# A decoder layer pipelined over five engines: a loop of one unit on every engine with single buffers, and one GpSimd root for both tiles

### Which function is being tuned?

```python
x = x + attn(layernorm(x))            # causal, RoPE on q and k, head size 64, then W_out
x = x + xattn(layernorm(x), ctx, ctx) # head size 8, biases bq bk bv bo
x = x + ffn(layernorm(x))             # x @ sign(W).T * scale + bias, clipped to +-100
```

### Which lines change?

The body of the loop is one unit instead of two, and TensorE runs that loop as well: the first seven and the last six steps are written out and the 25 between them are looped. The orders of the work on all engines and of the psum slots are new, and the last stage is 6 instead of 7. `xnT_hi` and `xnT_lo` have one buffer; the part that the v projection needs later is copied aside by a transfer into `xv`. `q_cos` and `k_cos` have one buffer each, and GpSimd writes the rotated values tile by tile (eight additions of 512 columns in a unit instead of four of 1,024) into `q_rot` and `k_rot`. GpSimd computes the root for the first layernorm for both tiles at once, on two columns. Waits inside the loop compare with a number that depends on the loop's register. The diff, cut to its core:

```diff
@@ -33,9 +33,7 @@
 def decoder_layer(nc, x, ctx_t, w_q, w_k, w_v_in, w_o, c_wq, c_wk, c_wv, c_wo, c_bq, c_bk, c_bv,
                   c_bo, f_w, f_scale, f_bias, ident_in, mask_in, rope_in, group_in, out):
     NT = x.shape[0] // P
-    LAST_STAGE = 7
-    LAST_STEP = NT // 2 - 2 + LAST_STAGE
-    LOOP_FROM, LOOP_TO = (LAST_STAGE + 2) // 2 * 2, NT // 2 - 2
+    LAST_STAGE = 6
 
     with ExitStack() as ctx:
         def sb(name, shape, dt=F32):
...
         rstd = [two(f"rstd{i}_", [P, 1]) for i in range(3)]
+
+        mv_x = sb("mv_x", [P, 2, 2])
+        veps_x, rstd_x = sb("veps_x", [P, 2]), sb("rstd_x", [P, 2])
         xn = [two(f"xn{i}_", [P, D]) for i in range(3)]
         xnT = two("xnT", [P, P])
 
-        xnT_hi = two("xnT_hi", [P, 2 * P], F32R)
-        xnT_lo = two("xnT_lo", [P, 2 * P], F32R)
-
+        xnT_split = sb("xnT_split", [P, 2, 2 * P], F32R)
+        xnT_hi, xnT_lo = xnT_split[:, 0, :], xnT_split[:, 1, :]
+        xv = two("xv", [P, 2, P], F32R)
 
         q_sin, q_swap, k_sin, k_swap = (two(n, [P, F]) for n in ("q_sin", "q_swap", "k_sin", "k_swap"))
-        q_cos = [two(f"q_cos{i}_", [P, F]) for i in range(2)]
-        k_cos = [two(f"k_cos{i}_", [P, F]) for i in range(2)]
+        q_cos, q_rot, k_cos, k_rot = (two(n, [P, F]) for n in ("q_cos", "q_rot", "k_cos", "k_rot"))
...
-        def run(eng, body):
-            for s in range(-1, LOOP_FROM):
+        def run(eng, body, last):
+
+            for s in range(-1, last):
                 body(Step(2 * s))
-            with eng.Fori(2 * LOOP_FROM, 2 * LOOP_TO - 1, 4) as s:
+            with eng.Fori(2 * last, NT - 3, 2) as s:
                 body(Step(s, 0, True))
-                body(Step(s, 2, True))
-            for s in range(LOOP_TO, LAST_STEP + 1):
+            for s in range(NT // 2 - 1, NT // 2 - 1 + last):
                 body(Step(2 * s))
...
+        V_A, Q0, SCORES_A, Q1, SCORES_B = range(5)
+        in_slot0 = [(2, 0, a_v), (1, 1, d_q0sin), (2, 0, d_sub), (1, 1, d_q1), (2, 1, d_sub)]
+        ATTEND_A, C_ATTEND_A, PROBS_T_B, ATTEND_B, V_B, C_ATTEND_B, PROBS_T_A = range(7)
+        in_slot1 = [(3, 0, a_oT), (4, 0, a_coT), (3, 1, a_pT), (3, 1, a_oT), (2, 1, a_v), (4, 1, a_coT),
+                    (2, 0, a_pT)]
+        C_SCORES_B, C_PROBS_T_A, K0, C_SCORES_A, C_PROBS_T_B, K1 = range(6)
...
+                if a2.exists():
+                    sp.sem_inc(s_to_xv)
+                    sp.dma_start(xv[a2.par][:].bitcast(F32), xnT_split[:, :, own(a2)].bitcast(F32)).then_inc(x_moved[a2.par], 16)
...
-            def projection_t(psum, of, half, t):
-
-                hi_x, lo_x = xnT_hi[t.upar], xnT_lo[t.upar]
+            def projection_t(psum, of, half):
+
                 for i in range(PAIRS // 2):
                     pair, cols = (PAIRS // 2) * half + i, psum[:, i * 2 * P:(i + 1) * 2 * P]
                     hi, lo = (w[of][:, pair * P:(pair + 1) * P] for w in (w_hi, w_lo))
-                    mm(cols, hi, hi_x[:], start=True, stop=False)
-                    mm(cols, hi, lo_x[:], start=False, stop=False)
-                    last = mm(cols, lo, hi_x[:], start=False, stop=True)
+                    mm(cols, hi, xnT_hi, start=True, stop=False)
+                    mm(cols, hi, xnT_lo, start=False, stop=False)
+                    last = mm(cols, lo, xnT_hi, start=False, stop=True)
                 return last
 
             def projection(psum, t):
-                hi_x, lo_x = xnT_hi[t.upar][:, own(t)], xnT_lo[t.upar][:, own(t)]
+                hi_x, lo_x = xv[t.par][:, 0, :], xv[t.par][:, 1, :]
                 for cols, hi, lo in zip(halves(psum), halves(w_hi[2]), halves(w_lo[2])):
...
-                                q, k = q_cos[part][t.upar], k_cos[part][t.upar]
+                                q, k = q_rot[part], k_rot[part]
...
+                if b6.exists():
+                    pe.wait_ge(*read_out(in_bank1, FFN_B, s))
+                    if not b6.exists(2):
+                        pe.wait_ge(rest_split, 1)
+                    if not b6.looped:
+                        pe.wait_ge(a_x2T, b6.n + 1)
+                    mm(ffn_psum_b[:, 0:D], x2nT[b6.par][:], fw[:], start=True, stop=True).then_inc(t_ffn, 1)
+                if b4.exists():
+                    pe.wait_ge(*read_out(in_slot2, C_SCORES_B, s))
+                    pe.wait_ge(a_cq, b4.n + 1)
+                    cross_scores(c_scores_psum_b, b4).then_inc(t_cs, 1)
+                if a3.exists():
+                    pe.wait_ge(*read_out(in_slot1, ATTEND_A, s))
...
-            for s in range(-1, LAST_STEP + 1):
-                step(Step(2 * s, 0, LOOP_FROM <= s < LOOP_TO))
...
+            run(pe, step, 6)
...
+                    if b2.exists(2):
+                        dve.wait_ge(g_k0, b2.through - 2)
+                    if not b2.exists(2):
                         dve.wait_ge(rope_ready, 1)
-                    times(k_cos[0][b1.upar], k0_psum, rope_c).then_inc(d_k0, 2)
-                if b4.exists():
...
+            def of(a, t):
+
+                return a[:].rearrange("p (i t c) -> p i t c", t=2, c=P)[:, :, t.par, :]
 
...
+            def root_x(t):
+                tt(veps_x[:], mv_x[:, :, 1], eps[:].broadcast_to([P, 2]), ALU.add).then_inc(g_veps[0], 2)
+                pool.wait_ge(g_veps[0], t.n + 1)
+                tt(rstd_x[:], veps_x[:], neg_half[:].broadcast_to([P, 2]), ALU.pow).then_inc(g_rstd[0], 2)
...
+                if a2.exists():
+                    pool.wait_ge(q0_swapped, SWAPS // 2 * a2.through)
+                    if not a2.looped:
+                        if a2.exists(2):
+                            pool.wait_ge(t_s, a2.n - 1)
+                    tt(of(q_rot[0], a2), of(q_cos[0], a2), of(q_swap[0], a2), ALU.add).then_inc(g_q0, 1)
...
                 if b0.exists():
                     if not b0.looped:
                         pool.wait_ge(d_mv[0], b0.n + 1)
-                    root(b0, 0)
+                    root_x(b0)
```

More of the change, by code:

```diff
@@ L145, in decoder_layer @@
         ctx_loaded = [sem(f"ctx_loaded{i}") for i in range(2)]
+        x_moved = [sem(f"x_moved{i}") for i in range(2)]
         y_stored = [sem(f"y_stored{i}") for i in range(2)]
@@ L320, in step @@
             def step(s):
[L321 to L331, removed]
-                if b4.exists():
-                    sp.sem_inc(s_to_res)
-                    sp.dma_start(x_res[b4.par][:], x[bass.ds(b4.n * P, P), :]).then_inc(res_loaded[b4.par], 16)
+                a0, b0, a2, b2, a3, b3 = (s.tile(*at) for at in ((0, 0), (0, 1), (2, 0), (2, 1), (3, 0), (3, 1),))
+                a6, b6 = (s.tile(*at) for at in ((6, 0), (6, 1),))
                 if a0.exists() and a0.exists(2):
@@ new lines, in step @@
+                if b4.exists():
[4 more added lines that the diff above has]
+                    pe.wait_ge(*read_out(in_slot1, ATTEND_A, s))
+                    pe.wait_ge(a_pT, a3.n + 1)
+                    pe.sem_inc(t_to_o)
+                    attend(attend_psum_a, a3).then_inc(t_o, 1)
+                if b5.exists():
+                    pe.wait_ge(*read_out(in_bank1, C_OUT_B, s))
+                    if not b5.looped:
+                        pe.wait_ge(a_coT, b5.n + 1)
+                    mm(c_out_psum_b[:, 0:D], coT[b5.par][:], cwo[:], start=True, stop=True).then_inc(t_cout, 1)
@@ new lines, in step @@
+                if a2.exists():
+                    pe.wait_ge(*read_out(in_slot0, V_A, s))
+                    if not a2.looped:
+                        pe.wait_ge(x_moved[a2.par], a2.landed)
+                    if not a2.exists(2):
+                        pe.wait_ge(w_split, 3)
+                    projection(v_psum_a, a2).then_inc(t_v, 1)
+                if a3.exists():
+                    if not a3.looped:
+                        pe.wait_ge(*read_out(in_bank0, OUT_A, s))
+                    if not a3.exists(2):
+                        pe.wait_ge(rest_in, ALL_REST)
+                    pe.wait_ge(a_oT, a3.n + 1)
+                    out_proj(out_psum_a, a3).then_inc(t_out, 1)
@@ new lines, in step @@
+                if a4.exists():
+                    pe.wait_ge(*read_out(in_slot2, C_PROBS_T_A, s))
+                    pe.wait_ge(g_cprobs, a4.n + 1)
+                    transposes(c_probs_t_psum_a, cprobs[a4.par]).then_inc(t_cpT, 1)
+                if b1.exists():
+                    pe.wait_ge(*read_out(in_slot0, Q0, s))
+                    if not b1.exists(2):
+                        pe.wait_ge(w_split, SPLIT_Q)
+                    if not b1.looped:
+                        pe.wait_ge(a_xT, b1.n + 1)
+                        pe.wait_ge(g_xlo, b1.n + 1)
+                    projection_t(q0_psum, 0, 0).then_inc(t_q0, 2)
@@ new lines, in step @@
+                if a5.exists():
+                    pe.wait_ge(*read_out(in_bank0, X2_T_A, s))
+                    pe.wait_ge(a_xn[2], a5.n + 1)
+                    transpose(x2_psum_a[:, 0:P], xn[2][a5.par][:], ident[:]).then_inc(t_x2T, 1)
+                if b4.exists():
```

(271 more changed lines are left out.)

846 lines of the change are left out of this document (302 added, 544 removed).

### Where does the old version spend its time?

How to read it: one execution, slowest core, us unless ns; L and a number is a source line. 1 busy time by engine, 2 the same in 40 slices (tenths; PEclk the granted TensorE clock), 3 DMA queues, 4 the chain that set the end, 5 groups by cost and what they waited for, 6 DMA issues and landing times.

```text
span 969.5 us, 43851 instructions
## 1 busy us (share of the span) xinstructions
PE 907.3 (94%) x18386; PEld 805.1 (83%) x18386; DVE 854.6 (88%) x1291; ACT 650.6 (67%) x1350; POOL 807.8 (83%) x968
## 2 busy tenths in 40 slices
PE   5689999999999999999999999999999999999984
PEld 2678888898899898889889888988888888888763
DVE  2789999899999899989999899999999999999852
ACT  2256676677777677667677676777777677776773
POOL 1678888898989898888898898988899898988764
PEclk9899999999999999999999999999999999999996
DMA  4544334434433443343344343444334344433200
GB/s 126 132 113 102 85 86 107 97 89 96 106 86 89 106 107 83 92 97 88 90 104 99 77 106 81 94 106 105 89 88 100 88 92 106 111 80 82 65 17 15
DMA packets 64515, 89.26 MB, mean 92 GB/s; under 512 B 13536, under 2 KB 47456, under 8 KB 64352
## 3 DMA queue, kind: packets, MB, share of 16 engines
q1 hardware_dynamic: 64352, 86.73, 39.0%
HBM read 15.37 MB, written 4.19 MB: 20 GB/s over the span
## 4 chain that ended last, share of the span: by engine, by line
PE 88%; DVE 3%; issue 3%; POOL 2%; ACT 2%; SPq 1%; DMA 1%; POOLq 0%; DVEq 0%
PE slot L462 11%; PE bank L437 11%; PE slot L430 7%; PE slot L445 7%; PE slot L421 6%; PE slot L392 6%; PE slot L393 6%; PE slot L394 6%; PE slot L455 5%; PE slot L400 3%; PE slot L402 3%; PE slot L401 3%; PE slot L409 2%; PE bank L613 1%; PE bank L563 1%
## 5 line engine op out<-in xcount | busy, mean ns | idle before, releaser
L392 PE MATMUL slot<-xnT_hi,w_hi 128*128 128x256 f32 x512 | 156.5, 306 | 7.7 <-POOL xnT_lo L1146 5.1
L393 PE MATMUL slot<-xnT_lo,w_hi 128*128 128x256 f32 x512 | 145.9, 285 | 0.0
L394 PE MATMUL slot<-xnT_hi,w_lo 128*128 128x256 f32 x512 | 145.8, 285 | 0.0
L437 PEld LDWEIGHTS bank<-wo,oT 128*128 128x128 f32 x1024 | 121.8, 192 | 6.0 <-DVE x L917 0.5
L437 PE MATMUL bank<-wo,oT 128*128 128x128 f32 x1024 | 124.8, 275 | 0.3 <-DVE x L917 0.3
L1042 POOL TENSOR_TENSOR rstd<-veps,neg_half 128x1 f32<-128x1 f32 x192 | 105.2, 548 | 15.0
L392 PEld LDWEIGHTS slot<-xnT_hi,w_hi 128*128 128x128 f32 x512 | 99.0, 193 | 9.7 <-issue 6.5
L393 PEld LDWEIGHTS slot<-xnT_lo,w_hi 128*128 128x128 f32 x512 | 99.4, 194 | 0.0
L394 PEld LDWEIGHTS slot<-xnT_hi,w_lo 128*128 128x128 f32 x512 | 98.8, 193 | 0.0
L430 PE MATMUL slot<-pT,v 64*64 64x64 f32 x4096 | 79.4, 219 | 18.0 <-issue 16.9
L858 DVE TENSOR_TENSOR q_sin<-slot,rope_s 128x1024 f32<-128x1024 f32 x64 | 78.0, 1219 | 15.5 <-PE slot L394 15.5
(11 more groups left out here) (162 smaller groups left out, 2791.4 us busy)
## 6 DMA issues: line engine op xcount, KB each, us to landing
q_swap<-q_sin SPq DMA_DIRECT2D x256, 128.0 KB, 2.4
k_swap<-k_sin SPq DMA_DIRECT2D x256, 128.0 KB, 2.5
x_in<-in_x SPq DMA_DIRECT2D x64, 64.0 KB, 2.0
x_res<-in_x SPq DMA_DIRECT2D x64, 64.0 KB, 2.8
ctxT<-in_ctx_t SPq DMA_DIRECT2D x64, 64.0 KB, 2.2
out_y<-y SPq DMA_DIRECT2D x64, 64.0 KB, 1.8
probs<-in_w_q SPq DMA_DIRECT2D x1, 512.0 KB, 4.2
probs<-in_w_k SPq DMA_DIRECT2D x1, 512.0 KB, 3.9
```

Of the source, the lines that this page charges most:

```text
L392: mm(cols, hi, hi_x[:], start=True, stop=False)
L393: mm(cols, hi, lo_x[:], start=False, stop=False)
L394: last = mm(cols, lo, hi_x[:], start=False, stop=True)
L437: last = mm(psum[:, 0:D], oT[t.par][:, pair, :], wo[:, pair, :], start=pair == 0, stop=pair == PAIRS - 1)
```

### How long did it take before?

| what | us |
|---|---|
| median of 3 runs | 969.75 |
| lowest and highest run | 966.74, 973.99 |
| the profiled execution, its own time | 971.33 |
| the profiled execution, span in the profile | 969.5 |
| TensorE busy | 907.3 (94% of the span) |
| VectorE busy | 854.6 (88%) |
| GpSimd busy | 807.8 (83%) |
| ScalarE busy | 650.6 (67%) |

### What did the forecast say?

The prediction took TensorE to bound the kernel and summed 970 - 5 (shorter pipeline) + 45 (jump back) + 5 (register arithmetic) = 1015 us. It predicted 1013 us, range 968 to 1052.

### Did it help?

The edit saved 1.2% of the run time.

The changed kernel takes 959.62 us in the median of 4 runs (959.16 to 961.56), against 971.87 us of the kernel before, run again beside it (966.74 to 974.50). The ratio is 0.9878 with a 95% interval of 0.9851 to 0.9904: 12.3 us less, 1.2% faster.

The account below looks back on a forecast made before the run.

Parts of the forecast that it names:

- What bounds the kernel: In the steady stretch TensorE sets the pace, busy 193.42 of 200 us; a unit takes about 28.6 us, under 1 us idle.
- The jump back, +45 us: TensorE's new loop: each jump probably finds the body's start gone and waits 1.8 us, for 25 passes, 45 us.
- the wait of 0.8 us once per unit: On TensorE, an "issue" wait making up most of a unit's idle time, for which the profile names no releaser.
- Register arithmetic in the waits, +5 us: TensorE's waits on counters, constants before, need register arithmetic in its sequencer: 0.1 to 0.3 us per unit, 5 us in all.
- The shorter pipeline, -5 us: At the run's end, where TensorE fills only 8.65 of 19.5 us, one stage less takes an estimated 5 us off.
- GpSimd and the single buffers, nothing: GpSimd's saved work is off the path and gives nothing; single buffers for rotated q and k add perhaps nothing.
- The 17.5 us that GpSimd was to save: On GpSimd, one power per unit comes off, 32 x 548 ns = 17.5 us, but off the path.
- The other side: TensorE's body start is prefetched or held; shorter pipeline and freer GpSimd take away 10 us: 960 us; over 1% faster 0.12.

### Why was the prediction wrong?

The main cause of the measured 12.3 us: TensorE no longer fetches its instructions in the steady part of the run. Written out, its program was fetched in 146 pieces of 16 KB, and TensorE stood for 16.2 us of the middle 600 us with nothing to wait for but its own instructions. With a loop body of one unit it fetched 37 pieces in all and one in the middle 600 us, and it was busy for 600 of 600 us. With only TensorE's steps written out again in the changed kernel, the time was 970.99 us. So 11.4 of the 12.3 us had come from there by the medians, and about 10 us by the ratios to the kernel before, which ran beside each. The rest of the change, the new orders, buffers and root together, is worth 0.2% and not clear of nothing (ratio 0.9982, interval 0.9959 to 1.0005): it took 7.1 us of TensorE's idle time in the middle away and added 5.6 us to its busy time over the run.

- **What bounds the kernel: right.** The prediction said that TensorE sets the pace, with under 1 us of idle time in a unit of about 28.6 us. The gain was that idle time. By the spacing of one matmul, a unit took 28.4 us before and takes 27.7 us now.
- **The jump back, +45 us: wrong, and this is the step that failed.** The prediction reasoned that TensorE's code comes in pieces of 16 KB, that a body of 75 KB is nearly five of them, and so that a jump "probably finds the start of the body gone". It had no row on how much TensorE's store holds; the fetches of the other engines, with their small bodies, could not tell. The store held the whole body: one fetched piece in 600 us, and no wait at the jump. The mechanism exists, at another size. With a body of two units, about 150 KB, the jump stood for 3.05 us in the mean, and the kernel took 1034.64 us, 6.3 us more for a pass and not the 1.8 us forecast. The forecast had the right mechanism for a body twice as long, at under a third of its cost.
- **What was missed with it.** If the body is held, the fetches themselves end, and with them the issue waits that the prediction had listed as part of the unit. It quoted the wait of 0.8 us once per unit and the 146 pieces, and did not ask whether the one causes the other. Together the waits and the fetches held the gain: 0.77 us of idle time (16.2 us over 21 units) in each looped unit, of which 0.64 us shows in the pace, since TensorE's busy time of a unit rose a little.
- **Register arithmetic in the waits, +5 us: not seen.** The estimate had no row behind its 0.1 to 0.3 us a unit. TensorE had no wait in the middle 600 us. Its busy time over the run rose by 5.5 us, but it did so (to 912.9 us) with the steps written out and constants in the waits as well, so that belongs to the rest of the change and not to the registers.
- **The shorter pipeline, -5 us: not seen.** TensorE's idle time outside the 600 us in the middle fell from 46.0 to 45.4 us, and without the issue waits in it, it rose from 39.8 to 43.6 us.
- **GpSimd and the single buffers, nothing: right for the time.** The 17.5 us that GpSimd was to save did not come off its work, though: it was busy 808.1 us instead of 807.8, as the eight smaller additions and the dearer power on two columns, which the sum of the prediction left out, took them back. With the two roots apart again the kernel took 961.02 us, 1.4 us more and inside the spread of the runs. VectorE was busy 564.5 instead of 559.1 us of the middle 600, since more units pass in it, and TensorE never waited for it there. No run put the second buffers back.
- **The other side.** The prediction named 960 us for the case that the start of the body stays held, and gave faster by over 1% a chance of 0.12. The condition was right. That the time was right too is luck: the 10 us were to come from the pipeline and GpSimd, and neither shows a gain, while the end of the fetches, which gave it, was not in the account. A case whose condition is a plain question of size, with no row to decide it, should have had a far larger chance.

The Trainium skill, Runtime: NRT & Kernel Launch, section "Instruction fetch mechanics", gives the instruction store of most engines as 32 KiB and that of the PE as 128 KiB or 2048 instructions, filled in 16 KiB blocks. By that, a body of about 1,150 instructions is held and one of about 2,300 is not, and the runs agree: one piece fetched in 600 us with the first, 108 pieces with the second. The same section warns that a taken branch whose target is outside "the current 2-page window" forces a fetch. On TensorE the jump back went over 75 KB, 4.6 pieces, without a fetch, so for this engine the measurement decides against a window of two pages, and against that section's preference for full unrolling as far as the body fits.

### What carries over to other kernels?

Where an engine that sets the pace runs straight-line code and shows issue waits inside runs of short instructions, count the fetched pieces and the bytes of one body: if the body of a loop fits into the engine's instruction store, looping it takes both the fetches and the waits away, here 1.2%. Measure the size first, because a body that does not fit costs far more than the loop can give, here 7.8% against the one that fits (1034.64 against 959.62 us). Here 75 KB fitted, 150 KB did not, and the limit between them was not measured. Do not look for gains on an engine that has slack while another never waits for it: GpSimd had 56 us in 600 here, and 11 us more work in them changed nothing.

### What did the runs show of the hardware?

- TensorE's loop of 575 matmuls and as many weight loads (about 75 KB) ran 600 us on one fetched piece; one of twice that size fetched 108 pieces in the same stretch.
- A jump to code that is no longer held cost 3.05 us of standing, where a data transfer of 64 to 128 KB in the same kernel took 1.8 to 3.0 us to land. In one pass, where TensorE had been idle for 3.35 of 3.8 us, the granted clock was 0.66 over the 5.2 us and 0.81 over the 9.0 us that followed; around another, with a wait of 3.09 us, it stayed at 1.00, and the mean over 600 us was 0.97. The Trainium skill, TensorE: Matmul & The Clock Gate, section "Part 1: The HAM clock gate", has the two levels at 1.2 and 2.4 GHz and an idle array falling to the lower one, and the pass with 0.66 agrees, while the other stayed at the upper one.
- Straight code was not fed without gaps: with TensorE's steps written out, a run of 64 matmuls of 64 columns, 17 ns a pair, stood for 1.62 us between its 54th and 55th, with no semaphore between them.
- On GpSimd a power on two columns took 707 ns and on one 548 ns, so the pair saves 0.39 us and not a whole power. Eight additions of 512 columns at about 1.28 us in place of four of 1,024 at 2.38 us cost 0.7 us a unit, and the engine's busy time stayed at 808 us.
